# Depthwise convolution: the last block's turned tap weights copied by ScalarE instead of VectorE

## The chip, the cores and the metric

One Trainium2 chip; the program runs on 8 cores at once, each with its own part of the input and with no exchange between them. The metric is the device time of the slowest core, in microseconds. The engines are named as the profile names them: PE is TensorE (PEld its weight loads), DVE is VectorE, ACT is ScalarE, POOL is GpSimd, SP is SyncE, which here only issues DMAs.

## The reference, cut to what matters

Input of 4 sequences of 1024 rows and 128 channels. A selective state-space layer, a mixture of 8 experts, the convolution below, and six layers of local attention with a feed-forward part each follow one another; the first three stages end with a residual sum of a normalized output. The convolution, the part that is touched, has 16 heads of 8 channels and 31 taps, and its weights depend on the row:

```python
H, K, P = (HEADS, KSIZE, PAD_L)          # 16, 31, 30
w = jnp.einsum('btc,fc->btf', x, w_lin).reshape(B, T, H, K)
w = jax.nn.softmax(w.astype(jnp.float32), axis=-1)
...
kidx = s_idx - t_idx + P                 # tap k of row t reads row t - 30 + k
mask = (kidx >= 0) & (kidx < K)
...
out = jnp.einsum('bhts,bhsr->bhtr', we, xh)
```

## The kernel before, in words

Two cores share a sequence, and each computes 640 rows, kept as 128 channels (partitions) by 640 columns. The expert stage and the convolution are one stage, `mix_stage`. Its work is cut into chunks of 256, 256 and 128 columns (chunks 0, 1, 2) and the tap weights into five blocks of 128 rows (blocks 0 to 4); chunk 0 needs blocks 0 and 1, chunk 1 needs 2 and 3, chunk 2 needs block 4 alone.

Each engine runs its own list of steps, written out by hand: `tensor` (L915), `scalar` (L1101), `vector` (L1218), `gpsimd` (L1344). An engine goes through its list strictly in order, and a step whose semaphore has not come holds up all that stands behind it. Steps of different engines meet by semaphores alone.

The tap weights of a block b take this way. PE makes the logits (`tap_logits`), DVE the softmax parts (`shifted`, `inverse`), ACT the exponential (`tap_exp`), and then each weight is split in three bf16 parts: `high`, `middle`, `low` on ACT, with the remainders `rest_high` and `rest_middle` on POOL. `taps_turn(pe, b, half)` (L756, matmuls on L763) transposes half of the parts by eight bf16 matmuls into PSUM bank 5; `taps_turned(eng, copy, b, half)` (L768) copies the bank, 96 partitions by 1024 bf16 values, to `conv_wt` in SBUF. There are ten such copies, two a block, all on DVE (L777) before. Bank 5 holds one half at a time: the next `taps_turn` waits for the copy before it (semaphore `v_wt`).

```python
def taps_turned(eng, copy, b, half):
    eng.wait_ge(S["v_tr"], 2 * b + half + 1)
    copy(w_t[...], k.bank_bf[5][0:96, :]...).then_inc(S["v_wt"], 1)
def act_copy(out, src):
    return nc.scalar.activation(out, src, ACT.Copy)
```

The convolution itself goes by groups of taps: 16 groups of two taps for chunks 0 and 1, 8 groups of four for chunk 2. `taps(pe, c, g)` (L811) spreads the turned weights over the channels into banks 6 and 7 in turn; a bank is free when the product of two groups before has been made. `products(dve, c, g)` (L832) multiplies with the shifted input into one of four buffers. The sum over the groups is shared: in chunk 1, groups 2, 5, 8, 11, 13 and 15 are added by PE into a bank (`add_mm`, L850), and the others by POOL (`add`, L867, nine instructions); `fold` (L880) halves POOL's sum, and `closed(dve, 1)` (L889, L893) puts both sums together and writes the chunk's last bank. `taps(2, 1)` reuses that bank and so waits for `closed(1)`, which waits for POOL's fold.

Between these stand the two normalizations of each finished chunk (kinds 5 and 6), each one chain across three engines: `centre` (PE, L664), `square` (ACT, L669), `variance` (PE, L674), `root` (ACT, L681 and L683), `scaled` (DVE, L693, L694 or L697, L699). `variance` waits for `square`:

```python
def square(act, kind, c):
    act.wait_ge(S["m_cen"], q + 1)
def variance(pe, kind, c):
    pe.wait_ge(S["m_sq"], q + 1)
```

Also between them stand twelve value-output products for the attention layers, which have nothing to do with the convolution: `vo(pe, n)` (L1466, sixteen matmuls into banks 2 and 3) and `vo_keep(act, n)` (L1481, two copies of 128 by 512 from PSUM). `vo(n)` waits until n keeps have been made, that is, for `vo_keep(n - 1)`, and for its own weights; SP loads the weights of n + 2 once `vo(n)` is done and stores the output of a keep to memory once it is made, in one queue.

PE's list around the change is: ..., `vo(6)`, `taps(1,6)`, `taps_turn(4,0)`, `taps(1,7)`, `add_mm(1,5)`, `taps(1,8)`, `taps(1,9)`, `vo(7)`, `taps(1,10)`, `centre(6,0)`, `taps(1,11)`, `add_mm(1,8)`, `taps(1,12)`, `taps_turn(4,1)`, `taps(1,13)`, `variance(6,0)`, `taps(1,14)`, `add_mm(1,11)`, `taps(1,15)`, `add_mm(1,13)`, `taps(2,0)`, `add_mm(1,15)`, `vo(8)`, `taps(2,1)`, `centre(5,1)`, `taps(2,2)`, `taps(2,3)`, `variance(5,1)`, `taps(2,4)`, `vo(9)`, ... The attention layers begin with the projections on L1653 at the end of chunk 2, some steps of which are woven into them.

The functions that the diff touches, with what calls them:

Of the kernel before, what the change touches and what calls it, by code (L numbers as in the profile page):

```python
# [452 lines left out]
def mix_stage(nc, k, dram, normed):  # L453
# [100 lines left out]
    def route_exp(act):  # L554
        act.wait_ge(S["b_link"], 9)
        nc.scalar.activation(top[:, 2, :], top[:, 2, :], ACT.Exp).then_inc(S["b_exp"], 1)
# [195 lines left out]
    def low(act, b):  # L752
        act.wait_ge(S["v_r2"], b + 1)
        nc.scalar.activation(w3[:, b % 2, :, 2, :], by_group(w_rest[:, b % 2, :]), ACT.Copy).then_inc(S["v_lo"], 1)
# [13 lines left out]
    def taps_turned(eng, copy, b, half):  # L768
        eng.wait_ge(S["v_tr"], 2 * b + half + 1)
        copy(w_t[:, half * (WG // 2):(half + 1) * (WG // 2), b * P:(b + 1) * P],  # L770
             k.bank_bf[5][0:96, :].rearrange("p (g t) -> p g t", t=P)).then_inc(S["v_wt"], 1)
# [134 lines left out]
    def vo_keep(act, n):  # L906
        layer_vo_keep(nc, k, act, n, 2)

    def gelu_set(act):
        act.preload_act_table_set("gelu_and_others")  # L910

    def exp_set(act):
        act.preload_act_table_set("natural_log_exp_and_others")
# [187 lines left out]
    def scalar(act):  # L1101
        gelu_set(act)
        gelu(act, 0, 0)
        gelu(act, 0, 1)
        route_keep(act)
        gelu(act, 1, 0)
        gelu(act, 1, 1)
        exp_set(act)
        route_exp(act)
        gelu_set(act)  # L1110
        gelu(act, 2, 0)
        gate_part(act, 0)
        gelu(act, 2, 1)
        gate_part(act, 1)
        gate_part(act, 2)
        gelu(act, 3, 0)
        gate_turned(act)
        gelu(act, 3, 1)
        gelu(act, 4, 0)
        gelu(act, 4, 1)  # L1120
        gelu(act, 5, 0)
        gelu(act, 5, 1)
        gelu(act, 6, 0)
        gelu(act, 6, 1)
        gelu(act, 7, 0)
        gelu(act, 7, 1)
        gelu(act, 8, 0)
        gelu(act, 8, 1)
        gelu(act, 9, 0)
        gelu(act, 9, 1)  # L1130
        square(act, 3, 0)
        exp_set(act)
        root(act, 3, 0)
        gelu_set(act)
        gelu(act, 10, 0)
        gelu(act, 10, 1)
        square(act, 4, 0)
        gelu(act, 11, 0)
        gelu(act, 11, 1)
        exp_set(act)  # L1140
        root(act, 4, 0)
        gelu_set(act)
        gelu(act, 12, 0)
        gelu(act, 12, 1)
        gelu(act, 13, 0)
        gelu(act, 13, 1)
        exp_set(act)
        tap_exp(act, 0)
        tap_exp(act, 1)
        gelu_set(act)  # L1150
        gelu(act, 14, 0)
        gelu(act, 14, 1)
        high(act, 0)
        gelu(act, 15, 0)
        gelu(act, 15, 1)
        middle(act, 0)
        high(act, 1)
        gelu(act, 16, 0)
        gelu(act, 16, 1)
        low(act, 0)  # L1160
        middle(act, 1)
        gelu(act, 17, 0)
        gelu(act, 17, 1)
        low(act, 1)
        gelu(act, 18, 0)
        gelu(act, 18, 1)
        square(act, 3, 1)
        exp_set(act)
        root(act, 3, 1)
        gelu_set(act)  # L1170
        gelu(act, 19, 0)
        gelu(act, 19, 1)
        square(act, 4, 1)
        exp_set(act)
        root(act, 4, 1)
        gelu_set(act)
        gelu(act, 20, 0)
        gelu(act, 20, 1)
        gelu(act, 21, 0)
        gelu(act, 21, 1)  # L1180
        exp_set(act)
        tap_exp(act, 2)
        gelu_set(act)
        gelu(act, 22, 0)
        gelu(act, 22, 1)
        high(act, 2)
        gelu(act, 23, 0)
        gelu(act, 23, 1)
        middle(act, 2)
        exp_set(act)  # L1190
        tap_exp(act, 3)
        square(act, 3, 2)
        root(act, 3, 2)
        low(act, 2)
        high(act, 3)
        square(act, 4, 2)
        root(act, 4, 2)
        middle(act, 3)
        vo_keep(act, 4)
        low(act, 3)  # L1200
        tap_exp(act, 4)
        high(act, 4)
        vo_keep(act, 5)
        square(act, 5, 0)
        middle(act, 4)
        root(act, 5, 0)
        low(act, 4)
        vo_keep(act, 6)
        vo_keep(act, 7)
        square(act, 6, 0)  # L1210
        root(act, 6, 0)
        vo_keep(act, 8)
        square(act, 5, 1)
        root(act, 5, 1)
        vo_keep(act, 9)
        square(act, 6, 1)

    def vector(dve):  # L1218
        route_top(dve)
        route_gates(dve)  # L1220
        gate_rest(dve, 0)
        gate_rest(dve, 1)
        gate_keep(dve, 0)
        weigh(dve, 0)
        gate_keep(dve, 1)
        weigh(dve, 1)
        gate_keep(dve, 2)
        gate_keep(dve, 3)
        weigh(dve, 2)
        weigh(dve, 3)  # L1230
        gate_keep(dve, 4)
        weigh(dve, 4)
        gate_keep(dve, 5)
        gate_keep(dve, 6)
        weigh(dve, 5)
        weigh(dve, 6)
        gate_keep(dve, 7)
        weigh(dve, 7)
        gate_keep(dve, 8)
        weigh(dve, 8)  # L1240
        scaled(dve, 3, 0)
        gate_keep(dve, 9)
        weigh(dve, 9)
        gate_keep(dve, 10)
        gate_keep(dve, 11)
        scaled(dve, 4, 0)
        weigh(dve, 10)
        shifted(dve, 0)
        weigh(dve, 11)
        gate_keep(dve, 12)  # L1250
        gate_keep(dve, 13)
        shifted(dve, 1)
        weigh(dve, 12)
        gate_keep(dve, 14)
        inverse(dve, 0)
        inverse(dve, 1)
        weigh(dve, 13)
        gate_keep(dve, 15)
        weigh(dve, 14)
        weigh(dve, 15)  # L1260
        gate_keep(dve, 16)
        taps_turned(dve, dve_copy, 0, 0)
        taps_turned(dve, dve_copy, 0, 1)
        gate_keep(dve, 17)
        weigh(dve, 16)
        taps_turned(dve, dve_copy, 1, 0)
        weigh(dve, 17)
        gate_keep(dve, 18)
        taps_turned(dve, dve_copy, 1, 1)
        scaled(dve, 3, 1)  # L1270
        products(dve, 0, 0)
        products(dve, 0, 1)
        products(dve, 0, 2)
        products(dve, 0, 3)
        gate_keep(dve, 19)
        weigh(dve, 18)
        products(dve, 0, 4)
        products(dve, 0, 5)
        scaled(dve, 4, 1)
        weigh(dve, 19)  # L1280
        products(dve, 0, 6)
        gate_keep(dve, 20)
        products(dve, 0, 7)
        shifted(dve, 2)
        weigh(dve, 20)
        products(dve, 0, 8)
        gate_keep(dve, 21)
        products(dve, 0, 9)
        inverse(dve, 2)
        gate_keep(dve, 22)  # L1290
        weigh(dve, 21)
        shifted(dve, 3)
        weigh(dve, 22)
        gate_keep(dve, 23)
        products(dve, 0, 10)
        weigh(dve, 23)
        products(dve, 0, 11)
        products(dve, 0, 12)
        inverse(dve, 3)
        scaled(dve, 3, 2)  # L1300
        products(dve, 0, 13)
        products(dve, 0, 14)
        taps_turned(dve, dve_copy, 2, 0)
        scaled(dve, 4, 2)
        products(dve, 0, 15)
        taps_turned(dve, dve_copy, 2, 1)
        shifted(dve, 4)
        taps_turned(dve, dve_copy, 3, 0)
        inverse(dve, 4)
        taps_turned(dve, dve_copy, 3, 1)  # L1310
        closed(dve, 0)
        products(dve, 1, 0)
        products(dve, 1, 1)
        products(dve, 1, 2)
        products(dve, 1, 3)
        products(dve, 1, 4)
        scaled(dve, 5, 0)
        products(dve, 1, 5)
        products(dve, 1, 6)
        products(dve, 1, 7)  # L1320
        products(dve, 1, 8)
        products(dve, 1, 9)
        taps_turned(dve, dve_copy, 4, 0)
        products(dve, 1, 10)
        products(dve, 1, 11)
        products(dve, 1, 12)
        products(dve, 1, 13)
        products(dve, 1, 14)
        taps_turned(dve, dve_copy, 4, 1)
        products(dve, 1, 15)  # L1330
        for x in (x_a, x_b):
            nc.vector.memset(x[UPPER, PAD:PAD + 1], 0.0)
        scaled(dve, 6, 0)
        closed(dve, 1)
        products(dve, 2, 0)
        products(dve, 2, 1)
        products(dve, 2, 2)
        products(dve, 2, 3)
        products(dve, 2, 4)
        scaled(dve, 5, 1)  # L1340
        products(dve, 2, 5)
        products(dve, 2, 6)
# [972 lines left out]
```

## Time and profile before

| | us |
|---|---|
| median of 3 runs | 775.18 |
| lowest and highest of them | 774.45, 890.12 |
| the profiled execution, its time | 774.86 |
| its span, first to last instruction, slowest core (core 7) | 773.1 |
| spans of the 8 cores | 770.9 to 773.1 |
| busy in the span: PE, ACT, DVE, POOL | 727.3, 618.9, 588.8, 445.2 |

The profiled execution is 1.76 us longer than its span. All times inside it count from the span's start. A row of a timeline has the start, the length, the engine, the line, the operation, what is written and read, the shapes, and how many instructions are merged; in brackets is the idle time before and what ended it.

### The profile page before, as it was taken

The numbers are of one execution on the slowest core, as the hardware profiler recorded it, in microseconds if no ns is written. First come the engines' busy times: TensorE is split into PE (matmuls) and PEld (weight loads), VectorE is DVE, ScalarE is ACT, GpSimd is POOL, SyncE is SP. The second block draws the span as 40 slices with busy tenths as digits, with TensorE's granted clock in tenths as the row PEclk, the third lists the DMA queues.
The fourth block names the chain that finished last, engine by engine and source line by source line (L and its number), as shares of the span: only waits on it lengthen the run. The fifth ranks groups of instructions, "written<-read, shape, count | busy, mean of one in ns | idle before, by whom it ended". The sixth has DMA issues, their size and how long they took to land.

```text
span 773.1 us, 16687 instructions; the slowest of 8 cores (770.9 to 773.1 us)
## 1 busy us (share of the span) xinstructions
PE 727.3 (94%) x5940; PEld 532.3 (69%) x5940; DVE 588.8 (76%) x1059; ACT 618.9 (80%) x1190; POOL 445.2 (58%) x276
## 2 busy tenths in 40 slices
PE   8767999997986999999999999999999999999986
PEld 2334777785754677777777777777777777777864
DVE  3897332588888788888888888888888888888442
ACT  5775847786457798999888998999888988999863
POOL 2775011458888786656666686556656686555410
PEclk9999999999999999999999999999999999999999
DMA  6911100002621010013000310013000100000000
GB/s 182 318 67 50 61 0 2 1 1 75 197 84 35 2 56 1 2 56 92 1 1 14 81 53 1 3 55 92 1 2 26 60 1 1 2 2 1 2 2 18
DMA packets 13975, 32.87 MB, mean 43 GB/s; under 512 B 3340, under 2 KB 5932, under 8 KB 12356
## 3 DMA queue, kind: packets, MB, share of 16 engines
q1 hardware_dynamic: 13892, 31.79, 13.3%
q8 instruction: 49, 0.80, 0.4%
q14 instruction: 34, 0.28, 0.1%
HBM read 27.26 MB, written 4.52 MB: 41 GB/s over the span
## 4 chain that ended last, share of the span: by engine, by line
PE 73%; issue 6%; POOL 6%; DVE 4%; ACT 3%; POOLq 0%; DVEq 0%; ACTq 0%
PE banks L1653 13%; PE banks L1895 13%; PE banks L1805 7%; PE banks L1873 7%; PE banks L1748 6%; PE banks L1956 5%; PE banks L522 4%; PE banks L544 4%; PE banks L1858 3%; POOL tap_acc L867 3%; PE banks L1987 2%; PE banks L1729 1%; PE banks L1926 1%; PE banks L1918 1%; POOL qk_rot L1713 1%
## 5 line engine op out<-in xcount | busy, mean ns | idle before, releaser
L1840 POOL TENSOR_TENSOR prob<-prob,row_inv 128x1024 f32<-128x1024 f32 x30 | 57.1, 1903 | 159.9 <-DVE row_inv L1835 159.9
L1706 POOL TENSOR_TENSOR qk_rot<-qk_rot,rot_b 128x1024 f32<-128x1024 f32 x60 | 142.0, 2367 | 0.1
L1713 POOL TENSOR_TENSOR qk_rot<-qk_rot,rnorm 128x1024 f32<-128x1024 f32 x60 | 114.2, 1904 | 28.6 <-ACT rnorm L1677 28.6
L1895 PEld LDWEIGHTS banks<-y_t,w_vo 128*128 128x128 f32 x960 | 118.0, 191 | 16.0 <-issue 13.3
L1895 PE MATMUL banks<-y_t,w_vo 128*128 128x128 f32 x960 | 127.8, 277 | 0.7 <-ACT y_t L1621 0.5
L1653 PE MATMUL banks<-w_qk,x_a 128*128 128x512 f32 x240 | 122.1, 611 | 1.8 <-DVE rot_b L1700 1.8
L1699 DVE TENSOR_TENSOR qk_rot<-banks,rot 128x512 f32<-128x512 f32 x120 | 83.0, 692 | 23.3 <-ACT qk_sq L1659 22.9
L1659 ACT ACTIVATE qk_sq<-banks 128x512 f32<-128x512 f32 x120 | 71.7, 597 | 23.5 <-PE banks L1653 19.9
L1700 DVE TENSOR_TENSOR rot_b<-banks,rot 128x512 f32<-128x512 f32 x120 | 81.7, 681 | 0.0
L1961 ACT ACT_TABLE_LOAD x60 | 77.0, 1283 | 1.1
L1748 PE MATMUL banks<-ident,qk_rot 128*128 128x128 f32 x480 | 73.8, 278 | 3.8 <-issue 2.0
L1748 PEld LDWEIGHTS banks<-ident,qk_rot 128*128 128x128 f32 x480 | 54.7, 141 | 27.5 <-issue 25.9
L1666 DVE TENSOR_REDUCE norm_sq<-qk_sq 128x16 f32<-128x1024 f32 x60 | 72.8, 1214 | 0.8
L1621 ACT ACTIVATE q_z<-banks 64x512 f32<-64x512 f32 x120 | 70.6, 588 | 2.9 <-PE banks L1748 1.1
L1805 PE MATMUL banks<-k_t,q_z 128*64 128x64 f32 x1920 | 69.1, 225 | 2.9 <-ACT banks L1793 2.9
L1805 PEld LDWEIGHTS banks<-k_t,q_z 128*64 128x64 f32 x1920 | 60.8, 138 | 12.6 <-ACT banks L1793 8.3
L1873 PE MATMUL banks<-prob_t,x_keys 64*128 64x512 f32 x240 | 67.7, 641 | 0.8 <-ACT prob_t L1621 0.6
L1956 PEld LDWEIGHTS banks<-xn,w 128*128 128x128 f32 x360 | 42.5, 179 | 25.6 <-issue 25.6
L573 ACT ACTIVATE moe_hid<-banks,evec 128x256 f32<-128x256 f32 (+1 forms) x96 | 35.8, 437 | 22.8 <-PE banks L522 21.6
L1956 PE MATMUL banks<-xn,w 128*128 128x128 f32 x360 | 53.0, 283 | 1.1 <-DVE xn L1943 0.8
L1653 PEld LDWEIGHTS banks<-w_qk,x_a 128*128 128x128 f32 x240 | 38.9, 192 | 20.7 <-issue 14.7
L1621 ACT ACTIVATE y_t<-banks 128x512 f32<-128x512 f32 x90 | 50.5, 596 | 2.9 <-PE banks L1873 1.8
(200 smaller groups left out, 1433.9 us busy)
## 6 DMA issues: line engine op xcount, KB each, us to landing
w_qk<-in_w_qk SPq DMA_DIRECT2D x6, 1024.0 KB, 5.1
vo_mem<-vo_out SPq DMA_DIRECT2D x8, 512.0 KB, 4.8
w_vo<-vo_mem SPq DMA_DIRECT2D x4, 1024.0 KB, 4.9
wv_t<-in_wv_t SPq DMA_DIRECT2D x12, 256.0 KB, 3.0
w_o<-in_w_o SPq DMA_DIRECT2D x12, 256.0 KB, 4.0
w_up<-in_w_up SPq DMA_DIRECT2D x1, 2048.0 KB
w_dn<-in_w_dn SPq DMA_DIRECT2D x1, 2048.0 KB
w<-in_w SPq DMA_DIRECT2D x6, 341.0 KB, 3.8
```

The lines of the kernel that those rows point to most:

```text
L1621: return nc.scalar.activation(out, src, ACT.Copy)
L1653: nc.tensor.matmul(bank[j % 2][:, :], x_a[:, blk(n)], w_qk[:, layer % 2, j * BANK:(j + 1) * BANK], start=True, stop=True).then_inc(S["proj ...
L1699: nc.vector.tensor_tensor(by_half(qk_rot[:, u, part]), raw, table(0), ALU.mult)
L1700: nc.vector.tensor_tensor(by_half(rot_b[:, part]), raw[:, :, ::-1, :], table(2 * DH), ALU.mult).then_inc(S["crossed%d" % j], 1)
L1706: nc.gpsimd.tensor_tensor(both, both, rot_b[:, side * INNER:(side + 1) * INNER], ALU.add).then_inc(S["rope%d" % side], 1)
L1713: nc.gpsimd.tensor_tensor(heads, heads, rnorm[:, u, side * HEADS:(side + 1) * HEADS].unsqueeze(2).broadcast_to([P, HEADS, DH]), ALU.mult). ...
L1748: ins = nc.tensor.transpose(turn_bank(u, 1 + j)[:, m * P:(m + 1) * P], qk_rot[:, u, (4 * j + m) * P:(4 * j + m + 1) * P], ident[:, :])
L1805: ins = nc.tensor.matmul(scores[64 * hpl:64 * hpl + 64, (2 * hpp + w2) * 2 * WIN:(2 * hpp + w2 + 1) * 2 * WIN], q_z[:, u, hp, w, :, :].rea ...
L1873: ins = nc.tensor.matmul(out_bank(u, w2)[:, :], x_keys[64 * w2:64 * w2 + 64, g % 3, wb, :], prob_t[64 * w2:64 * w2 + 64, wb, :, :].rearran ...
L1895: ins = nc.tensor.matmul(out_bank(u, 6)[:, 0:BLK], w_vo[:, layer % 2, HP * r + hp, :], y_t[:, i, :], start=(i == 0), stop=(i == HEADS - 1))
L1956: ins = nc.tensor.matmul(ffn[0:m, j * BLK:(j + 1) * BLK], w1[:, s, col + r:col + r + m], xn[:, :], start=True, stop=True)
L1961: act.preload_act_table_set(name)
```

## The change

The two copies of block 4's turned weights leave DVE's list and enter ACT's. Nothing else is moved; PE's, POOL's and SP's lists stay as they are.

```diff
@@ scalar(act)
         middle(act, 4)
         root(act, 5, 0)
         low(act, 4)
+        taps_turned(act, act_copy, 4, 0)
         vo_keep(act, 6)
+        taps_turned(act, act_copy, 4, 1)
         vo_keep(act, 7)
         square(act, 6, 0)
         root(act, 6, 0)
@@ vector(dve)
         products(dve, 1, 9)
-        taps_turned(dve, dve_copy, 4, 0)
         products(dve, 1, 10)
         products(dve, 1, 11)
         products(dve, 1, 12)
         products(dve, 1, 13)
         products(dve, 1, 14)
-        taps_turned(dve, dve_copy, 4, 1)
         products(dve, 1, 15)
```

## Rows read from the trace of the kernel before

**Rows 1.** Busy by stretch, core 7: length, PE, PEld, DVE, ACT, POOL, clock, DMA
```profile
192.00:208.00 16.00, 14.96 (x128) 11.53 (x128) 13.97 (x26) 6.29 (x14) 14.10 (x12) 1.00 0.59 182
```

**Rows 2.** Chain of waits, one link near 206 us: start, length, what
```profile
205.78 1.27 POOL tap_acc L867
```

**Rows 3.** Timeline, POOL, 195 to 208 us: start, length, instructions
```profile
195.87 11.18 POOL L867 TENSOR_TENSOR tap_acc<-tap_acc,conv_prod 128x512 f32<-128x512 f32 x8
```

**Rows 4.** Timeline, DVE, 195 to 213 us
```profile
195.97 1.47 DVE L699 TENSOR_TENSOR x_in<-nout,x_in 128x256 f32<-128x256 f32 x1
...
200.81 0.68 DVE L777 COPY conv_wt<-banks 96x1024 bf16<-96x1024 bf16 x1
...
202.98 2.03 DVE L832 TENSOR_TENSOR conv_prod<-x_c,banks 128x512 f32<-128x512 f32 x3 [0.30 <-PE banks L811]
...
207.89 0.42 DVE L889 TENSOR_TENSOR conv_total<-conv_folded,banks 128x256 f32<-128x256 f32 x1 [0.95 <-POOL conv_folded L880]
...
212.53 0.54 DVE L699 TENSOR_TENSOR x_in<-nout,x_in 128x256 f32<-128x256 f32 x1
```

**Rows 5.** Timeline, PE, 196 to 209 us
```profile
196.84 0.61 PE L763 MATMUL banks<-ident_bf,conv_w 128*96 128x128 bf16 x8
...
199.72 1.16 PE L1466 MATMUL banks<-w_o,wv_t 64*128 64x128 f32 x16
...
202.56 0.38 PE L811 MATMUL banks<-conv_wt,spread 96*128 96x256 bf16 x2
...
202.78 0.61 PE L763 MATMUL banks<-ident_bf,conv_w 128*96 128x128 bf16 x8
...
203.45 0.59 PE L674 MATMUL banks<-nsq,mean 128*128 128x256 f32 x2
...
203.88 0.38 PE L811 MATMUL banks<-conv_wt,spread 96*128 96x256 bf16 x2
...
206.86 1.16 PE L1466 MATMUL banks<-w_o,wv_t 64*128 64x128 f32 x16
...
208.82 0.40 PE L811 MATMUL banks<-conv_wt,spread 96*128 96x128 bf16 x4 [0.80 <-DVE x_b L893]
```

**Rows 6.** Timeline, ACT, 196 to 210 us
```profile
196.73 1.08 ACT L1481 ACTIVATE vo_out<-banks 128x512 f32<-128x512 f32 x2
...
200.93 1.09 ACT L1481 ACTIVATE vo_out<-banks 128x512 f32<-128x512 f32 x2 [3.11 <-PE banks L1466]
...
201.90 0.39 ACT L669 ACTIVATE nsq<-banks 128x256 f32<-128x256 f32 x1
...
208.07 1.08 ACT L1481 ACTIVATE vo_out<-banks 128x512 f32<-128x512 f32 x2 [3.06 <-PE banks L1466]
...
209.74 0.38 ACT L669 ACTIVATE nsq<-banks 128x256 f32<-128x256 f32 x1 [0.59 <-PE banks L664]
```

**Rows 7.** Groups by line and shape, ACT, whole span: busy us, mean ns
```profile
L319 ACT ACTIVATE b_rep<-banks 128x1024 f32<-128x1024 f32 x16 | 16.1, 1007 | 1.3 <-PE banks L265 1.3
```

**Rows 8.** DMA issues, part 6 of the page: size, us to landing
```profile
vo_mem<-vo_out SPq DMA_DIRECT2D x8, 512.0 KB, 4.8
```

**Rows 9.** Timeline, PE of core 0, 194 to 203 us
```profile
194.50 1.91 PE L850 MATMUL banks<-conv_prod,ident 128*128 128x256 f32 x4
...
202.04 1.03 PE L850 MATMUL banks<-conv_prod,ident 128*128 128x256 f32 x4
```

**Rows 10.** Busy by stretch, core 0 (columns as in rows 1)
```profile
190.00:192.00 2.00, 0.65 (x5) 0.37 (x6) 1.62 (x5) 1.59 (x3) 1.92 (x3) 1.00 0.31 96
...
194.00:196.00 2.00, 2.00 (x7) 1.53 (x6) 1.38 (x4) 1.46 (x3) 2.00 (x3) 0.50 0.85 308
```

**Rows 11.** Busy by stretch, core 7, after the stage's end
```profile
225.00:260.00 35.00, 28.23 (x215) 16.59 (x217) 29.62 (x42) 23.47 (x50) 30.63 (x16) 0.90 0.07 19
```

**Rows 12.** Span and mean granted clock, by core
```profile
core 4: 770.9 us, clock 0.995
...
core 7: 773.1 us, clock 0.992
```

## The prediction, written before the changed kernel had run

> **What bounds the kernel now.** The change touches one stretch, chunk 1 of the convolution, so I read that stretch and not the whole. The busy time by stretch comes first [rows 1]: of the 16 us from 192 to 208, PE is busy 14.96, POOL 14.10, DVE 13.97 and ACT 6.29. Three engines are nearly full and ACT is the free one, so shares alone don't say which of the three ends the stretch. The chain of waits does [rows 2]: the last add of the chunk is on POOL at 205.78, and POOL's fold and then `closed(1)` on DVE follow it. POOL's timeline [rows 3] shows its eight adds from 195.87 as one block of 11.18 us, 1.40 each; nothing in between is long enough to be a wait for a product. DVE's timeline agrees from the other side [rows 4]: it sat idle for 0.95 us before `closed(1)` (207.89), released by the fold (L880). PE, too, waited 0.80 us before `taps(2,1)` at 208.82 [rows 5], for what `closed(1)` writes. So chunk 1 ends by POOL's adds, with PE 0.80 us behind. The end of chunk 1 in turn starts chunk 2, and chunk 2 the first attention layer.
>
> **What leaves DVE.** Two copies of 0.68 us, the one at 200.81 [rows 4] and its twin after the three products that begin at 202.98. Back to back such an instruction takes 0.60 us of DVE, so 1.2 us of work goes. Its worth on the path is nothing. Without the first, `products(1,10)` can start at 200.81 + 0.42 = 201.23 (its taps follow `vo(7)` on PE) in place of 200.81 + 0.60 = 201.41, 0.2 us earlier, but `products(1,12)` at 202.98 waited 0.30 us for PE's taps anyway [rows 4], which cancels it; behind the second stands only `products(1,15)`, and DVE then waits 0.95 us for POOL. The saving lies under PE's and POOL's work.
>
> A rule of the Trainium skill speaks for the move (Perfetto Trace Analysis, section Optimizing Scalar/DVE Operations): an operation that either engine can do runs faster on VectorE if that has a performance mode, but may be worth moving if VectorE is saturated. By it the sum would be up to 1.2 us faster. The rows show DVE 87% busy but released by others where it matters, so I give this only the rival below.
>
> **What ACT gets.** A copy of 96 by 1024 from PSUM. ACT has no such row with bf16 on both sides; the nearest is 128 by 1024 float32 from PSUM, 1007 ns [rows 7]. The lower bound is DVE's own 0.68 us for this copy [rows 4], the upper the 1.09 us of the two 512-wide copies of a keep [rows 6]. I take 1.01, less 0.10 of overlap with the next instruction (two keeps take 1.09 us, but `square` starts 0.97 after their begin, 200.93 to 201.90 [rows 6]). Two copies are 1.8 us in an engine with 9.7 us idle: free as work. The price is in the order.
>
> **First copy.** PE's `taps_turn(4,0)` ends at 197.45 [rows 5]; the copy runs from 197.50, and `vo_keep(6)`, which began at 196.73 [rows 6], now begins at 198.41 and ends near 199.50. Who waits for it: `vo(7)` on PE, at 199.72 [rows 5]. 0.2 us of cover is left, and SP's store of that output moves as much with nobody waiting. Cost 0; with a copy of 1.09 still 0, by 0.1.
>
> **Second copy.** Here the list is in a bad order. `taps_turned(4,1)` waits for `taps_turn(4,1)`, which on PE stands behind `add_mm(1,8)` and `taps(1,12)` and runs 202.78 to 203.39 [rows 5]. Behind the waiting copy on ACT stand `vo_keep(7)` (200.93 before), `square(6,0)` (201.90) and `root(6,0)`, and PE waits for `square(6,0)` in `variance(6,0)`, which ran at 203.45 [rows 5]. New times on ACT: the copy at 203.44, `vo_keep(7)` at 203.44 + 0.91 = 204.35, `square(6,0)` at 204.35 + 0.97 = 205.32, its end at 205.71, `variance(6,0)` at 205.76. PE stands still for 205.76 - 203.45 = 2.31 us, and all that is behind it is late by so much: `taps(1,14)`, three `add_mm`, `taps(1,15)`, `taps(2,0)`, `vo(8)`.
>
> What of the 2.31 us reaches the end of the chunk, by both ways:
> - By POOL: `taps(1,14)` comes 0.43 after `variance` (203.45, 203.88 [rows 5]), so at 206.19. A product starts 0.42 after its taps (202.56 [rows 5] and 202.98 [rows 4]): 206.61, and takes 0.69: 207.30. POOL's add follows after 0.12, at 207.42. It was at 205.78 [rows 2]. That is +1.64; the other 0.67 us were the product's lead over POOL. The fold and `closed(1)` move by the same 1.64.
> - By PE: `vo(8)` starts at 206.86 + 2.31 and the 0.80 us of waiting behind it [rows 5] vanish: +1.51.
> The later one counts: +1.64 us. `add_mm(1,15)` has ended when `vo(8)` starts at 209.17, before `closed(1)` at 207.89 + 1.64 = 209.53, so that sum waits for POOL alone.
>
> **Behind the chunk.** `vo_keep(8)` follows `vo(8)` and moves by 2.31 (208.07 to 210.38 [rows 6]); `square(5,1)` stands behind it on ACT and can start 0.97 later, 211.35. By the chunk's shift it is due at 209.74 + 1.64 = 211.38. It just fits. `vo(9)` needs that keep, but stands six steps further on PE. SP's queue stores the output of `vo_keep(7)` at 205.4 in place of 202.0; the loads for `vo(8)` and `vo(9)` are issued ahead of that store. The keep that needs the store's buffer back is `vo_keep(9)`, behind `square(5,1)`, and the store lands 4.8 us after its issue [rows 8], at 210.2, in time. From there all engines move together, and I find no wait that would swallow the shift. In sum: DVE 0, first copy 0, second copy +1.64. The profiled execution has 774.86 us (span 773.1 and 1.76 around it), 0.32 under the median of the runs shown: 774.86 + 1.64 = 776.5. With a copy of 0.68 the wait is 0.33 shorter and the sum 776.2; with 1.09 it is 776.6. The forecast's own range is 776.1 to 777.0.
>
> **Rivals.**
> - *TensorE drops to its lower clock behind the new stall.* For: halvings happen in this part of the program; core 0 ran at 0.50 granted (1.2 GHz) from 194 to 196, after PE had been busy 0.65 of 2.00 us from 190 [rows 10], and four matmuls of L850 took 1.91 us there against 1.03 at the full 2.4 GHz [rows 9]. Against: PE is fully busy up to 203.45 and 2.3 us is one gap alone. Some 4.4 us of PE work lie between the stall and `taps(2,1)`; with 3 us of time at half speed, 1.5 us come on top: 778.0.
> - *DVE set the pace after all*, its 1.2 us come back and the copy on ACT finds cover: 773.7. Against: the 0.95 us of idle before `closed(1)`, and no row gives `square(6,0)` a way past the copy. Decided by whether `variance(6,0)` waits.
> - *Not slower, by the clock's pattern.* The slowest core pays for half-clock stretches after the stage: core 7 has 0.90 granted from 225 to 260 [rows 11]; core 4 (mean clock 0.995 against 0.992) ends 2.2 us sooner [rows 12]. If the shift of 1.64 us puts those thin stretches elsewhere on all slow cores, the 2.2 us go and the sum is 774.86 + 1.64 - 2.2 = 774.3. It decides from the point where no core pays. For: cores of one run differ in this though they run one program. Against: the time is that of the slowest of eight cores, so all eight would have to be spared.
> - *DVE collides with POOL in chunk 2.* The residual add on L699 took 1.47 us at 195.97, beside an add of POOL, and 0.54 at 212.53 [rows 4]. If the new phase makes the second as slow as the first: +0.9, 777.4. Both engines move by the same 1.64, which speaks against it.
> - *The copy's wait hides*, because `taps_turn(4,1)` gets ahead: PE's list is unchanged, so no.
>
> **How the numbers follow.** Chances: forecast 0.62, lower clock 0.15, clock's pattern 0.10, collision 0.06, DVE's pace 0.05, something unseen 0.02. The range reaches from 774.7, above the two faster cases, to 778.2, over the collision and the lower clock: what lies outside is 0.05 of DVE's pace, most of the pattern's 0.10, and the tail. A measurement of this kernel can tell about 2% (15.5 us) from no change, and every case is far inside: faster 0.01, same 0.98, slower 0.01.
>
> **What would show it.** Right: on ACT, a wait of some 3.9 us before the copy at 203.4, then the two keeps and `square(6,0)` at 205.3; on PE, a wait of 2.3 us at L674 named after `square`; POOL's last add of chunk 1 after a gap of 1.6 us; `closed(1)` at 209.5. Wrong: no wait at L674, or `taps(2,1)` not later than 209.5 although the wait is there, or a first projection (L1653, 214 us) that is not late by 1.6. A granted clock under 1.00 between 205 and 210 would name the first rival.

## The result, and the profile after

The changed kernel took 777.12 us (median of 9 runs, 775.15 to 778.60), the one before 774.90 in the runs beside it. The ratio is 1.0029, with a 95% interval of 1.0017 to 1.0041: 2.2 us slower, where 1.64 had been forecast. The time lies inside the stated range. Two of the nine runs of the kernel before (854.01 and 890.12 us) fell in a slower state of the chip, and all ratios here leave such runs out.

Spans and mean granted clocks of three cores after. The eight spans lie further apart than before (771.3 to 775.3 us, where they were 770.9 to 773.1), and the mean clock alone doesn't tell why:

```profile
core 5: 773.4 us, clock 0.997
core 6: 771.5 us, clock 0.997
core 7: 775.3 us, clock 0.991
```

**Core 6, an undisturbed core.** It shows the change without any fall of the clock in this stretch. First ACT, to be held against [rows 6]; L774 is the copy on ScalarE:

```profile
196.04 1.02 ACT L774 ACTIVATE conv_wt<-banks 96x1024 bf16<-96x1024 bf16 x1 [0.90 <-PE banks L763]
196.96 1.07 ACT L1481 ACTIVATE vo_out<-banks 128x512 f32<-128x512 f32 x2
201.99 1.02 ACT L774 ACTIVATE conv_wt<-banks 96x1024 bf16<-96x1024 bf16 x1 [3.97 <-PE banks L763]
202.91 1.07 ACT L1481 ACTIVATE vo_out<-banks 128x512 f32<-128x512 f32 x2
203.87 0.39 ACT L669 ACTIVATE nsq<-banks 128x256 f32<-128x256 f32 x1
...
209.03 1.08 ACT L1481 ACTIVATE vo_out<-banks 128x512 f32<-128x512 f32 x2 [3.06 <-PE banks L1466]
```

The reader is to see the two copies, 1.02 us each, and the 3.97 us that ACT stands before the second of them, until the transpose (PE, L763) is done. The keep, at 202.91, and `square(6,0)`, at 203.87, stand queued behind it. PE of the same core, against [rows 5]:

```profile
198.28 1.16 PE L1466 MATMUL banks<-w_o,wv_t 64*128 64x128 f32 x16
...
204.31 0.70 PE L674 MATMUL banks<-nsq,mean 128*128 128x256 f32 x2 [2.13 <-ACT nsq L669]
204.85 0.38 PE L811 MATMUL banks<-conv_wt,spread 96*128 96x256 bf16 x2
...
207.82 1.16 PE L1466 MATMUL banks<-w_o,wv_t 64*128 64x128 f32 x16
209.07 0.40 PE L811 MATMUL banks<-conv_wt,spread 96*128 96x128 bf16 x4
```

`vo(7)` (198.28) has no wait. `variance(6,0)` (204.31, L674) has one of 2.13 us, released by `square`; before there was none. And POOL, against [rows 3]: seven adds in one block, then a gap of 1.87 us for a product that came late, and the last add:

```profile
194.43 9.74 POOL L867 TENSOR_TENSOR tap_acc<-tap_acc,conv_prod 128x512 f32<-128x512 f32 x7
206.03 1.27 POOL L867 TENSOR_TENSOR tap_acc<-tap_acc,conv_prod 128x512 f32<-128x512 f32 x1 [1.87 <-DVE conv_prod L832]
```

To compare cores and kernels I use one distance: from `closed(0)` (DVE, L893, the write of chunk 0) to `closed(1)` (DVE, L889, the sum of chunk 1). In the kernel before, core 7 has its `closed(0)` at

```profile
191.78 0.42 DVE L893 TENSOR_TENSOR x_b<-conv_folded,banks 128x256 f32<-128x256 f32 x1 [0.35 <-POOL conv_folded L880]
```

and `closed(1)` at 207.89 [rows 4]: 16.11 us. Seven of its eight cores have 16.08 to 16.12; core 0, with a clock at half from 193 us, has 16.88. After, core 6:

```profile
190.33 0.42 DVE L893 TENSOR_TENSOR x_b<-conv_folded,banks 128x256 f32<-128x256 f32 x1 [0.34 <-POOL conv_folded L880]
...
208.14 0.42 DVE L889 TENSOR_TENSOR conv_total<-conv_folded,banks 128x256 f32<-128x256 f32 x1 [0.37 <-POOL conv_folded L880]
```

That is 17.81 us, 1.70 more, and 17.81 to 17.85 stand on all five cores (0, 1, 2, 3 and 6) that had the full clock in this stretch. The first projection (L1653) is late by 1.70 as well: 22.21 us behind `closed(0)` before, 23.91 after.

**Cores 4, 5 and 7, whose clock fell.** On core 5 the granted clock fell behind the new wait. PE had been busy 0.31 of 2.00 us from 202 to 204; from 206 to 208 the clock is at 0.50 (1.2 GHz):

```profile
202.00:204.00 2.00, 0.31 (x4) 0.03 (x1) 1.04 (x2) 1.87 (x3) 1.86 (x2) 1.00 0.46 134
...
206.00:208.00 2.00, 2.00 (x7) 1.48 (x6) 0.94 (x5) 0.10 (x1) 1.75 (x2) 0.50 0.33 132
```

Its PE rows of that time, at half clock, and its `closed(1)`:

```profile
206.83 1.91 PE L850 MATMUL banks<-conv_prod,ident 128*128 128x256 f32 x4
```

```profile
209.84 0.42 DVE L889 TENSOR_TENSOR conv_total<-conv_folded,banks 128x256 f32<-128x256 f32 x1 [1.34 <-PE banks L850]
```

Four matmuls of L850 take 1.91 us in place of 1.03, and DVE now waits 1.34 us for PE's adds and not for POOL. The distance is 209.84 - 190.46 = 19.38, 1.57 more than on core 6. Cores 4 and 7 paid twice, for they had also been at half clock from 192 us on. Core 7 has its L850 at half clock (first row), and then `vo(7)`, second row, waited for the keep that the first copy had pushed back:

```profile
193.73 1.91 PE L850 MATMUL banks<-conv_prod,ident 128*128 128x256 f32 x4
...
200.11 1.16 PE L1466 MATMUL banks<-w_o,wv_t 64*128 64x128 f32 x16 [0.76 <-ACT vo_out L1481]
```

Their distances are 20.93 and 20.95.

**What came back.** From the first projection to the softmax sum on L1832 (PE, then DVE), near 263 us, core 7 took 49.37 us before and 48.11 after; a core with no loss of clock there takes 47.61. The stretch of [rows 11] now has a clock of 0.95 on core 7 in place of 0.90:

```profile
225.00:260.00 35.00, 27.50 (x201) 15.59 (x199) 30.17 (x46) 23.90 (x53) 30.81 (x16) 0.95 0.09 35
```

The clock was not kept there, though: on seven of the eight cores after, core 7 among them, it is at half for a while between 244 and 252 us. What changed is where in the work this comes. Core 6 after, which takes 47.61 us all the same, and core 7 before:

```profile
244.00:248.00 4.00, 3.86 (x15) 1.35 (x11) 2.48 (x3) 2.19 (x4) 1.95 (x1) 0.57 0.01 4
```

```profile
248.00:252.00 4.00, 3.04 (x12) 2.01 (x13) 3.96 (x7) 3.75 (x9) 2.72 (x3) 0.67 0.00 0
```

On core 6 the fall begins some 30 us behind the first projection, on core 7 before some 35 us behind it, and that one had another fall 11 us behind it, near 225.

The account of core 7, from before to after: `closed(0)` 1.30 us earlier (190.48; in the execution before, it had a half-clock stretch near 181), +4.94 from there to the first projection (27.15 against 22.21), -1.26 behind it. Together +2.38, and the span is 2.2 longer.

### The profile page after: what moved, and what is told of

Same layout as the page of the kernel before. It is cut to its first block, busy times and chain, and to the rows that moved or that the text cites. A ratio compares the mean times of both kernels' runs of the same rounds, so it can differ in the third digit from the quotient of the medians.

```text
span 775.3 us, 16687 instructions; the slowest of 8 cores (771.3 to 775.3 us)
## 1 busy us (share of the span) xinstructions
PE 728.5 (94%) x5940; PEld 533.0 (69%) x5940; DVE 587.4 (76%) x1057; ACT 620.6 (80%) x1192; POOL 445.3 (57%) x276
## 4 chain that ended last, share of the span: by engine, by line
PE 72%; POOL 7%; issue 6%; ACT 3%; DVE 3%; POOLq 0%; DVEq 0%; ACTq 0%
PE banks L1895 13%; PE banks L1653 13%; PE banks L1805 7%; PE banks L1873 7%; PE banks L1748 6%; PE banks L1956 5%; PE banks L522 4%; PE banks L544 4%; PE banks L1858 3%; POOL tap_acc L867 3%; PE banks L1987 2%; POOL qk_rot L1706 1%; PE banks L1729 1%; PE banks L1926 1%; PE banks L1918 1%
## 5 line engine op out<-in xcount | busy, mean ns | idle before, releaser
L1653 PE MATMUL banks<-w_qk,x_a 128*128 128x512 f32 x240 | 121.7, 608 | 2.4 <-DVE rot_b L1700 2.4
L1653 PEld LDWEIGHTS banks<-w_qk,x_a 128*128 128x128 f32 x240 | 38.9, 192 | 22.4 <-issue 15.3
```

What stands on the lines that cost most here:

```text
L1653: nc.tensor.matmul(bank[j % 2][:, :], x_a[:, blk(n)], w_qk[:, layer % 2, j * BANK:(j + 1) * BANK], start=True, stop=True).then_inc(S["proj ...
```

## The experiments

Two theories stood against each other. *Order*: what costs is the wait of the second copy at the head of ScalarE's queue, by what is queued behind it, and the lower clock comes on top because PE stands still. *Work*: ScalarE's longer copies cost, wherever they stand. "Halving" is a granted clock of 0.50. Each ratio is to the kernel before on the same chip.

| kernel | ratio (95% interval) | wait at L674, us | distance on undisturbed cores, us | cores with a halving at 204 to 209 us |
|---|---|---|---|---|
| changed | 1.0029 (1.0017 to 1.0041) | 2.13 | 17.81 | 3 of 8 |
| changed_again | 1.0024 (1.0014 to 1.0035) | 2.13 | 17.81 | 1 of 8 |
| second_only | 1.0026 (1.0016 to 1.0035) | 2.13 | 17.79 | 2 of 8 |
| filled_wait | 1.0010 (1.0002 to 1.0019) | 0.19 | 17.81 | 0 |
| between_copy | 1.0008 (0.9999 to 1.0018) | 1.16 | 16.84 | 0 |
| wait_only | 1.0002 (0.9994 to 1.0011) | 1.23 | 16.88 | 0 |
| first_only | 0.9996 (0.9987 to 1.0005) | none | 16.10 | 0 |
| late_copies | 0.9993 (0.9985 to 1.0002) | none | 16.11 | 0 |
| before_filled | 0.9989 (0.9980 to 0.9997) | none | 16.10 | 0 |
| late_filled | 0.9988 (0.9978 to 0.9997) | none | 16.10 | 0 |

**changed_again.** No edit.

> The changed kernel once more, as the measure for the other three. Order theory: PE waits 2.1 to 2.3 us at variance(6,0) (L674) on every core, and from closed(0) (L893) to closed(1) (L889) a core takes 17.8 us where before it took 16.1, +1.70; on some cores the granted clock falls to 0.50 (1.2 GHz) right behind that wait and 1.6 us come on top, and such a core is then the slowest. Ratio to before 1.002 to 1.004. Rival, that the first result was a matter of which cores were slow by chance: ratio within 0.999 to 1.001.

As expected: 776.84 us against 774.88. One core (6) was at half clock at 192 and again at 206, with a distance of 20.96 and the longest span, 775.6.

**filled_wait.**

```diff
         taps(pe, 1, 13)
+        keep_busy(nc, pe, k.mask[:, 0, :], bank[4], 9)
         variance(pe, 6, 0)
```

> The changed kernel with nine dummy matmuls (128x512 bf16, into bank 4, read by nobody) on PE ahead of variance(6,0), about 1.95 us of work inside the 2.3 us wait. Theory (the clock falls because PE stands still there): no core shows a clock of 0.50 between 204 and 211 us, closed(0) to closed(1) is 17.8 us on every core without an earlier halving, and the ratio is 1.001 to 1.003, below that of the changed kernel by about 0.001. Rival (the halving has nothing to do with the wait): halvings behind the wait as often as in the changed kernel, and the same ratio. Should the dummies outlast the wait: over 17.9 us.

PE of core 0, the dummies (L107; the trace has eight of the nine) and `variance(6,0)` behind them:

```profile
203.54 1.89 PE L107 MATMUL banks<-mask 128*128 128x512 bf16 x8
205.62 0.70 PE L674 MATMUL banks<-nsq,mean 128*128 128x256 f32 x2 [0.19 <-ACT nsq L669]
```

The wait shrank from 2.13 to 0.19 us, the distance stayed at 17.81 (three cores with a halving at 192 have 19.44 to 19.49), and no core fell to half clock behind it. Eight cores without a fall, against 6 of 24 behind the bare wait, could still be chance. The times say more: all eleven runs lie between 774.99 and 776.18 us, while four of the seven runs of changed_again lie above, up to 778.00, and the ratio went from 1.0024 to 1.0010 on the same chip. So the halving comes with the idle PE, and not with the order as such.

**late_copies.** The copies behind what they held up:

```diff
-        taps_turned(act, act_copy, 4, 0)
         vo_keep(act, 6)
-        taps_turned(act, act_copy, 4, 1)
+        taps_turned(act, act_copy, 4, 0)
         vo_keep(act, 7)
         square(act, 6, 0)
+        taps_turned(act, act_copy, 4, 1)
         root(act, 6, 0)
```

> Both copies on ScalarE, but each behind what it held up: the list is vo_keep(6), first copy, vo_keep(7), square(6,0), second copy, root(6,0). Order theory: no wait at L674, closed(0) to closed(1) back at 16.1 us, ratio 0.999 to 1.001; root(6,0) starts about 0.3 us later and nobody waits. Rival, that ScalarE's longer copy (1.02 against 0.68 us) or its 1.8 us of added work is what costs: a distance of 17 us or more and a ratio of 1.001 to 1.003. Rival, that relief of VectorE is worth something when ScalarE does not wait: a distance under 15.8 us and a ratio under 0.999.

ACT and then DVE of core 7:

```profile
202.05 0.39 ACT L669 ACTIVATE nsq<-banks 128x256 f32<-128x256 f32 x1
203.58 1.02 ACT L774 ACTIVATE conv_wt<-banks 96x1024 bf16<-96x1024 bf16 x1 [1.14 <-PE banks L763]
204.50 0.46 ACT L681 ACTIVATE nrstd<-banks,eps 128x256 f32<-128x256 f32 x1
```

```profile
191.94 0.42 DVE L893 TENSOR_TENSOR x_b<-conv_folded,banks 128x256 f32<-128x256 f32 x1 [0.33 <-POOL conv_folded L880]
...
208.04 0.42 DVE L889 TENSOR_TENSOR conv_total<-conv_folded,banks 128x256 f32<-128x256 f32 x1 [1.08 <-POOL conv_folded L880]
```

The same two copies of 1.02 us, the same transposes to wait for, and the loss is gone: 208.04 - 191.94 = 16.10. ScalarE's work costs nothing. VectorE's relief is worth nothing either, it only waits longer for POOL, 1.08 us in place of 0.95. The interval of the ratio holds 1, so no gain is shown.

**between_copy.** The second copy between the keep and the square:

```diff
-        taps_turned(act, act_copy, 4, 1)
         vo_keep(act, 7)
+        taps_turned(act, act_copy, 4, 1)
         square(act, 6, 0)
```

> As the changed kernel, but the second copy stands behind vo_keep(7) and ahead of square(6,0), so vo_keep(7) no longer stands in the wait. Order theory: the copy runs from 203.4 for 0.91 us, square(6,0) begins then, variance(6,0) waits 2.31 - 0.97 = 1.34 us in place of 2.31; by POOL 1.34 - 0.65 = 0.69 us reach closed(1): closed(0) to closed(1) 16.8 us, ratio 1.0005 to 1.0015 with no or few halvings behind so short a wait. Rival, that the wait for the transpose alone decides and not what is queued behind it: 17.8 us as in the changed kernel.

```profile
204.40 0.70 PE L674 MATMUL banks<-nsq,mean 128*128 128x256 f32 x2 [1.16 <-ACT nsq L669]
```

This is PE of core 3. The wait is 0.97 shorter and so is the distance (16.84), by the length of the keep that no longer stands in the queue. The loss goes by what is queued behind the copy. Four cores had a halving at 192 and `vo(7)` waiting (18.5 us).

**first_only.** Of the change, only the first copy moves:

```diff
+        taps_turned(act, act_copy, 4, 0)
         vo_keep(act, 6)
...
-        taps_turned(dve, dve_copy, 4, 0)
         products(dve, 1, 10)
```

> Only the first copy (4,0) moves to ScalarE, ahead of vo_keep(6); the second stays on VectorE. Prediction's step: cost 0, for vo(7) has 0.2 us of cover; closed(0) to closed(1) 16.1 us, no wait at L674, ratio 0.999 to 1.001. Exception expected from the changed kernel's cores 4 and 7: a core whose clock falls to 0.50 near 192 to 196 us has vo(7) waiting about 0.8 us for the keep and comes out near 17.8 us. Rival, that the first copy carries part of the 1.70: over 16.3 us on undisturbed cores.

On seven cores 16.09 to 16.11 and no wait: the first copy costs nothing there. On core 6, at half clock from 192.9, `vo(7)` waits as foreseen:

```profile
200.65 1.16 PE L1466 MATMUL banks<-w_o,wv_t 64*128 64x128 f32 x16 [0.76 <-ACT vo_out L1481]
```

but the distance is 17.19 and not the 17.8 expected. A halved core of late_copies has 16.83 to 16.86, so the first copy alone adds 0.35 us, on such cores only. POOL's row shows where the rest of the 0.85 us went by which `vo(7)` is later than there: POOL waits just 0.45 us before its last two adds, where late_copies runs its last six in one block.

```profile
204.68 2.69 POOL L867 TENSOR_TENSOR tap_acc<-tap_acc,conv_prod 128x512 f32<-128x512 f32 x2 [0.45 <-DVE conv_prod L832]
```

With the second copy in ScalarE's list that cover is gone. A core of changed_again that was halved at 192 us alone (core 4) has 19.46, 1.65 over the others, where the halved core of wait_only below, without a first copy on ScalarE, is only 0.84 over the others (17.72 against 16.88). There the first copy costs some 0.8 us.

**second_only.** Of the change, only the second copy moves:

```diff
         vo_keep(act, 6)
+        taps_turned(act, act_copy, 4, 1)
         vo_keep(act, 7)
...
-        taps_turned(dve, dve_copy, 4, 1)
         products(dve, 1, 15)
```

> Only the second copy (4,1) moves to ScalarE, between vo_keep(6) and vo_keep(7); the first stays on VectorE. Order theory: the whole loss, a wait of 2.1 us at L674, closed(0) to closed(1) 17.8 us on undisturbed cores, ratio 1.002 to 1.004. Rival, that both copies are needed for the loss: under 17.3 us.

The whole loss: 17.78 to 17.80 on six cores, 19.35 on the two with a halving behind the wait, ratio as in the changed kernel.

**wait_only.** The kernel before with one wait and no work added:

```diff
         vo_keep(act, 6)
+        act.wait_ge(S["v_tr"], 10)
         vo_keep(act, 7)
```

> The kernel before, both copies on VectorE, with one added wait on ScalarE ahead of vo_keep(7), for the second transpose of block 4. No work is added anywhere. Order theory: vo_keep(7) starts at 203.4 in place of 200.9, square(6,0) 0.97 later, its end at 204.8, so variance(6,0) waits 1.4 us; closed(0) to closed(1) 16.11 + 1.4 - 0.65 = 16.9 us, ratio 1.0005 to 1.002. Rival, that the copy's own 0.91 us on ScalarE is what costs and the wait is harmless: 16.1 us.

ACT and PE of core 0:

```profile
203.02 1.08 ACT L1482 ACTIVATE vo_out<-banks 128x512 f32<-128x512 f32 x2 [5.61 <-PE banks L763]
```

```profile
204.44 0.70 PE L674 MATMUL banks<-nsq,mean 128*128 128x256 f32 x2 [1.23 <-ACT nsq L669]
```

A wait alone makes 0.77 us of distance (16.88), as expected, though the wait at L674 is 1.23 us and not 1.4. The rival that only the copy's length counts is out. The time hardly shows it (1.0002, the interval reaches 1.0011), below the 1.0005 expected.

**late_filled and before_filled.** filled_wait had shown that dummy work holds the clock. The kernel before has two waits of PE of its own just ahead of this stretch:

```diff
         taps(pe, 0, 12)
+        keep_busy(nc, pe, k.mask[:, 0, :], bank[5], 4)
         centre(pe, 3, 2)
...
         taps_turn(pe, 3, 1)
+        keep_busy(nc, pe, k.mask[:, 0, :], bank[1], 4)
         taps(pe, 1, 0)
```

> The late placement of both copies (as late_copies) with four dummy matmuls (128x512 bf16, read by nobody) on PE in each of two waits that before has: ahead of centre(3,2), a wait of 1.14 us, and ahead of taps(1,0), a wait of 1.02 us. Theory, from filled_wait: halvings of the clock come from thin stretches of PE, and the ones near 180 and 192 us, which put closed(0) at 191.8 us in place of 190.5 or stretch the way to closed(1) by 0.8, go away on most cores: closed(0) at 190.5 us and closed(1) 16.1 us later on all of them, slowest core about 1 us sooner, ratio 0.997 to 0.9995. Rival, that two short fills are too little work or delay centre(3,2): halvings near 180 and 192 remain, ratio 0.999 to 1.001.

> The same two fills in the kernel before, with the copies left on VectorE. If the place of the copies is worth nothing in itself, the same ratio as late_filled within 0.0005; if the late placement has a gain of its own, late_filled is the faster by more than that.

PE of core 5 in late_filled, both fills and what follows them:

```profile
176.83 1.03 PE L107 MATMUL banks<-mask 128*128 128x512 bf16 x4
178.15 0.49 PE L664 MATMUL banks<-x_b,centre 128*128 128x128 f32 x2 [0.29 <-POOL x_b L638]
...
188.76 1.03 PE L107 MATMUL banks<-mask 128*128 128x512 bf16 x4
189.95 0.39 PE L811 MATMUL banks<-conv_wt,spread 96*128 96x256 bf16 x2 [0.16 <-DVE conv_wt L777]
```

The waits are 0.29 and 0.16 us in place of 1.14 and 1.02. On none of the sixteen cores of the two kernels is there a halving near 180 or 192 us, where the kernel before had one on seven of eight, and every distance is 16.08 to 16.12. `closed(0)` is at 190.2 to 191.3, not at 190.5 everywhere as expected: 190.5 to 191.8 before. Both beat the kernel before by 0.1%, 773.75 and 773.78 us against 774.75, with intervals that end at 0.9997. The place of the copies makes no difference between them, so what both gain comes with the fills. On the slowest core of before_filled (core 0, span 771.7 us) `closed(0)` comes at 190.75, 1.03 us earlier than on the slowest core of the kernel before, whose span is 1.4 longer.

## Why the prediction was right, and where it fell short

- *Chunk 1 ends by POOL, DVE's relief is worth nothing.* Right: in late_copies the distance is that of before. The rule of the Trainium skill weighed ahead (Perfetto Trace Analysis, Optimizing Scalar/DVE Operations), that it may pay to move work off a saturated VectorE, names a gain that this case doesn't have: VectorE was 87% busy and not what was waited for.
- *ScalarE's copy 1.01 us less 0.10.* Measured 1.02, and the next instruction 0.92 behind its start.
- *First copy 0, by 0.2 us of cover.* Right on undisturbed cores (`vo(7)` 7.95 us behind `closed(0)`, 7.94 before). This step failed where PE has been at half clock just before: there the transpose, and the keep behind its copy, are late, and `vo(7)` waits 0.76 us. In place of 0 the copy costs 0.35 us alone and some 0.8 together with the second, and the slowest cores of the changed kernel (4 and 7) and of changed_again (6) are such cores. The cover had been read from a core with no halving at this place.
- *Second copy.* `variance(6,0)` later by 2.31: measured 2.31 (13.98 against 11.67 us behind `closed(0)`). +1.64 at `closed(1)`: measured +1.70. The 0.06 are 0.11 more from `variance` to `taps(1,14)` (204.31 to 204.85, in place of 0.43) less 0.05 that POOL's add followed its product sooner. The whole shift reaches the first projection, as said. The mechanism is the strict order of ScalarE's queue. The Trainium skill says of ScalarE and VectorE that they take their queues strictly first in, first out (TensorE: Matmul & The Clock Gate, section Architectural detail: the array is 16× 32×32, not 1× 128×128), and the rows of ACT agree: on core 6 `vo(7)` ended at 198.28 + 1.16 = 199.44, and its keep began at 202.91.
- *The sum.* +1.64 was the price for an undisturbed core, and taken for the program. This is the step that failed in size: the time is the slowest core's, and the rival of the lower clock, given 0.15, came true beside the forecast. Behind the bare 2.13 us wait 6 of 24 cores were at half clock, at least one in each of the three profiled executions; behind the shorter or filled waits 0 of 24. Its price, put at 1.5 us, was 1.57. The 0.15 had been argued from one gap of one core, and the time is a maximum over eight. That the total still came within 0.6 us of the forecast is partly luck: on core 7 the sum is made of +4.94, -1.30 and -1.26, and the forecast had none of the last two and a third of the first.
- *The rival of the clock's pattern*, given 0.10, came true in part too. From the first projection to L1832 five cores of before took 48.8 to 49.4 us. In the changed kernel all eight take 47.6 to 48.1, and in filled_wait 47.6 all. Over the 88 cores of the eleven traces this time goes by the place of the fall: read in steps of 0.5 us, it is 47.6 us with no fall, 47.6 to 48.0 where the fall begins 29.3 to 30.3 us behind the first projection, 48.1 to 48.5 where it begins 28.4 to 29.0 behind it, and 48.6 and more where it begins 34 us or more behind it. This gives back over a microsecond, and closes the account of filled_wait: its slowest core (6) is 0.46 us earlier at `closed(0)` than core 7 before, loses 3.38 from there to the first projection and takes 1.76 less behind it, +1.16 in all, and its span is 1.2 longer (774.3 against 773.1).
- *Collision on L699 in chunk 2.* Did not come: 0.54 us again, on all eight cores.

What stays open: why the costly late fall (34 us or more behind the first projection) came on none of the 32 cores of the four kernels with a shift of 1.7 us, and on 15 of the 40 cores of the five kernels without a shift. No run here shifts the program without adding a wait. Open, too, is why only some cores fall behind the bare wait. All six that did are among the eleven of the 24 that had not been at half clock near 180 us; of the thirteen that had, none fell. That is a coincidence of places in the traces, not a cause shown.

## What to carry to other kernels

Before an operation goes to an engine with free time, look at the head of that engine's queue: at the moment when the new operation can run, and at what stands behind it until then. Here 1.8 us of work were free in one place and cost 1.7 us in another, two steps away. Where time is the maximum over cores, price the bad case by the chance that any core has it, and check a cover on the core that was disturbed, not on the one that was not.

## What the runs showed of the hardware that had not been expected

A wait of TensorE of 2.13 us, with dense work before and behind it, was followed by a fall to 1.2 GHz on 6 of 24 cores, all of them without a fall near 180 us; the same wait with 1.9 us of dummy matmuls in it was followed by none on 8 cores. The same fall of the clock cost over a microsecond in one place of the first attention layer and nothing 5 us earlier. Matmuls that compute nothing, put where PE waits anyway, made the kernel before some 0.1% faster (0.9989, interval to 0.9997).
